# Metaformer layer on eight cores: bias-network inputs on VectorE alone, the first normalisation in halves with sums on TensorE, projections taken early, one GpSimd output

**Trace summary.** One profiled execution on the slowest core, in us unless ns is written; L12 is line 12 of the kernel. 1 busy time (PEld: TensorE's weight loads), 2 busy tenths in 40 slices (PEclk: granted clock), 3 DMA queues, 4 the chain that ended last, 5 costly groups with the idle time before them and its releaser, 6 DMA issues.

```text
span 359.9 us, 4561 instructions; the slowest of 8 cores (356.8 to 359.9 us)
## 1 busy us (share of the span) xinstructions
PE 312.8 (87%) x1720; PEld 125.6 (35%) x1720; DVE 273.0 (76%) x404; ACT 196.2 (55%) x255; POOL 108.9 (30%) x97
## 2 busy tenths in 40 slices
PE   0458967999999998999899999789999999999960
PEld 0117323442332332232232333134355554644450
DVE  6977867779678676987989889754818776599954
ACT  3745430063454374666768777886552665598030
POOL 6804530022022022088702888165002010000005
PEclk9995898999999999999899999999989999999995
DMA  6918999100000894805952800000000000000004
GB/s 119 270 20 205 256 205 202 5 0 0 3 0 1 154 198 83 265 2 110 215 111 82 248 3 0 3 0 2 0 0 2 0 2 0 1 3 0 0 2 175
DMA packets 11942, 26.51 MB, mean 74 GB/s; under 512 B 6864, under 2 KB 8912, under 8 KB 10896
## 3 DMA queue, kind: packets, MB, share of 16 engines
q1 hardware_dynamic: 9328, 23.70, 28.5%
q10 hardware_dynamic: 2592, 2.52, 2.9%
HBM read 24.47 MB, written 1.70 MB: 73 GB/s over the span
## 4 chain that ended last, share of the span: by engine, by line
PE 48%; issue 20%; DMA 9%; ACT 9%; DVE 8%; SPq 2%; ACTq 2%; POOLq 1%; POOL 1%; DVEq 0%
PE acc L701 11%; PE ring L685 8%; DMA bias<-tab 6%; PE ring L635 6%; PE ring L748 5%; PE ring L667 4%; PE ring L655 4%; PE ring L768 3%; ACT zp L885 3%; ACT xn L923 3%; DMA bias<-L_conv_mlp_b 2%; PE acc L592 2%; DVE ring L1072 2%; ACTq L872 1%; POOLq L186 1%
## 5 line engine op out<-in xcount | busy, mean ns | idle before, releaser
L1072 DVE CUSTOM_DVE_ANT_1 ring<-ring,bias 128x1024 f32<-128x1024 f32 x64 | 77.6, 1239 | 11.9 <-PE ring L667 9.8
L885 ACT ACTIVATE zp<-zp 128x1024 f32<-128x1024 f32 x64 | 66.1, 1050 | 22.5 <-issue 10.3
L701 PE MATMUL acc<-zp,v 128*64 128x512 f32 x256 | 68.8, 620 | 2.6 <-ACT zp L885 2.6
L569 POOL TENSOR_TENSOR zp<-zp,bias 128x1024 f32<-128x1024 f32 x16 | 37.8, 2362 | 107.7 <-ACT zp L878 107.7
L1079 DVE TENSOR_TENSOR zp<-ring,bias 128x1024 f32<-128x1024 f32 x48 | 58.0, 1220 | 10.0 <-PE ring L685 8.9
L685 PE MATMUL ring<-qk 64*128 64x512 f16 x384 | 53.8, 382 | 0.5 <-DVE zp L1079 0.2
L667 PE MATMUL ring<-qk 64*128 64x512 f16 x128 | 35.5, 384 | 6.8 <-DVE cm L1072 2.4
L635 PE MATMUL ring<-xn,room 128*128 128x512 f16 x144 | 34.4, 387 | 0.6 <-DVE xn L373 0.6
L768 PE MATMUL ring<-xn,room 128*128 128x512 f16 x144 | 31.7, 379 | 0.0
L685 PEld LDWEIGHTS ring<-qk 64*128 64x128 f16 x384 | 17.1, 95 | 37.2 <-issue 12.5
L878 ACT ACTIVATE zp<-ring 128x1024 f32<-128x1024 f32 x16 | 16.4, 1022 | 18.7 <-PE ring L685 17.0
(11 more groups left out here) (149 smaller groups left out, 438.9 us busy)
## 6 DMA issues: line engine op xcount, KB each, us to landing
bias<-tab SPq DMA_DIRECT2D x14, 952.0 KB, 18.1
room<-L_ffn_W SPq DMA_DIRECT2D x2, 2304.0 KB, 10.5
bias<-tab ACTq DMA_DIRECT2D x2, 952.0 KB, 15.6
room<-L_conv_qkv_w SPq DMA_DIRECT2D x1, 1728.0 KB, 11.7
t<-x SPq DMA_DIRECT2D x3, 512.0 KB, 7.8
out<-t SPq DMA_DIRECT2D x4, 256.0 KB, 2.5
qk<-L_conv_proj_w SPq DMA_DIRECT2D x2, 288.0 KB, 5.1
out<-t ACTq DMA_DIRECT2D x2, 256.0 KB, 2.1
```

Source lines behind the costliest of these rows:

```text
L569: nc.gpsimd.tensor_tensor(scores, scores, score_bias(u, j), ALU.add).then_inc(S["pool_added"], 1)
L701: last = nc.tensor.matmul(acc[SEAT * hh:SEAT * (hh + 1), f, :], v[:, j, 2 * p + hh, :], zp[:, (u * NT + j) % Z, hh, :], start=first, stop= ...
L885: nc.scalar.activation(probs(u, j), probs(u, j), ACT.Exp, scale=SCALE).then_inc(S["p_ready"], 1)
L1072: nc.vector.tensor_tensor_reduce(out=image(buf[:, :]), in0=image(buf[:, :]), in1=max_bias(u, hh, i), scale=1.0, scalar=-3.0e38, op0=ALU.ad ...
```

**Old kernel.**

| before | |
|---|---|
| time, median of 3 (lowest, highest) | 361.31 us (360.42, 361.47) |
| profiled execution, its time | 361.72 us |
| span of its slowest core (all: 356.8 to 359.9) | 359.9 us |
| busy: TensorE, VectorE, ScalarE, GpSimd | 87%, 76%, 55%, 30% |
| TensorE busy in 66 to 100, 100 to 200, 200 to 300, 300 to 345 us | 33.3, 96.6, 95.7, 43.9 us |
| granted TensorE clock in 0 to 20, 20 to 33, 33 to 45, 66 to 100 us | 1.00, 0.79, 0.80, 1.00 |
| loads of the bias from the table, 952 KB each | 16 |
| from issue to landing of an output store, ScalarE's queue | 2.1 us |

**Computes.**

```python
# x: (8, 384, 32, 32); 8 heads of 48, n = 1024 tokens of one image
x = x + conv(_ln_c(x))              # _ln_c: (v - mean) / sqrt(var + 1e-6) over the 384 channels
t = to_tokens(x)
t = t + ffn(_ln_t(t))
...
def conv(x):                        # attention
    qkv = tokens @ qkv_w + qkv_b
    attn = einsum('bhnd,bhmd->bhnm', q * 48 ** -0.5, k) + relative_bias   # (8, 1024, 1024)
    out = einsum('bhnm,bhmd->bhnd', softmax(attn), v) @ proj_w + proj_b
def relative_bias():                # a network of one hidden layer on the offsets of two positions
    rel = (coords[:, None] - coords[None]) / 31
    return transpose(gelu(rel @ mlp_w1 + mlp_b1) @ mlp_w2 + mlp_b2)       # 192 hidden, 8 heads
def ffn(x):                         # twice: weights replaced by signs in 5 row groups, y = x @ W.T + b,
    ...                             # y * 128 / (max|y| + 1e-5), clipped; a gelu between the two
```

**Modification.** The pre-activations are laid out as six chunks of 128 partitions by 1024 (four of the first 128 hidden units, two that hold the last 64 twice, for two stretches of rows) instead of eight of 96 by 1024, all made by VectorE. x is loaded in halves of 512 tokens, and means, squares, deviations and normalised halves follow one another, half by half. The channel sums and sums of squares of the first normalisation are no longer made by VectorE: TensorE adds the three channel blocks in PSUM. The low weight parts move from GpSimd (with a VectorE pass ahead) to VectorE in one operation. The projections' first halves are cut into three parts that start as their operands come, the table's products stand in `PE_ORDER` too, and projections of later pairs stand earlier. The loads for the query and key weights come in three pieces; the bias of the first pair comes with the rows for unit 0 first, all on SyncE's queue. TensorE begins with 20 products that nobody reads. GpSimd makes one of the six output additions instead of two.

```diff
+HEAD_ROWS = HT // 2 * PITCH
+HIDDEN = ((0, 0), (0, 1), (0, 2), (1, 0), (0, 3), (1, 1))
+WARM = 20
...
 PE_ORDER = order("""
-    qkh0.0 qkh1.0 qkh0.1 qk0.0 qk1.0 qk0.1 m0.0 m0.1 m0.2 m0.3 v0 m0.4 m0.5 m0.6 m0.7 v1 ct0 m1.0 m1.1 v2 s0.0 s0.1
-    s0.2 s0.3 m1.2 qkh1.1 m1.3 qk1.1 v3 m1.4 s0.4 m1.5 pv0.0 m1.6 m1.7 pv0.2 s0.5 pv0.1 ct1 s0.6 m2.0 qkh0.2 m2.1
...
+    ta0 ta1 mean0.0 ta2 tb0 ta3 mean0.1 var0.0 tb1 rstd0.0 qka0.0 qka1.0 qka0.1 qkb0.0 qkb1.0 qkb0.1 var0.1 qkc0.0
+    qkc1.0 rstd0.1 qkc0.1 qk0.0 qk1.0 qk0.1 v0 v1 m0.0 m0.1 qkh1.1 qk1.1 m0.2 v2 m0.3 m0.4 m0.5 m0.6 qkh0.2 m0.7
+    qk0.2 qkh1.2 qk1.2 ct0 qkh0.3 qk0.3 m1.0 qkh1.3 qk1.3 m1.1 v3 m1.2 s0.0 s0.1 s0.2 s0.3 m1.3 m1.4 pv0.0 s0.4 m1.5
...
-SHARED_OUTS = (2, 4)
-OWN_OUTS = (0, 1, 3, 5)
+SHARED_OUTS = (2,)
+OWN_OUTS = (0, 1, 3, 4, 5)
...
+    def load_bias(eng, p, first, end, done):
+
+        for r in range(RT):
+            src = bass.AP(tab.tensor, tab.offset + 2 * p * PTS + r * PITCH + first, [[1, WD], [PTS, 2], [1, end - first]])
+            eng.dma_start(bias[r * WD:(r + 1) * WD, p % 2, :, first:end], src).then_inc(done, 16)
...
-            load_bias(sp, 0, range(RT // 2))
-            load_bias(sp, 1, range(RT))
+            load_bias(sp, 0, HEAD_ROWS, ROW, bias_in[0])
+            load_bias(sp, 0, 0, HEAD_ROWS, bias_rest)
+            load_bias(sp, 1, 0, ROW, bias_in[1])
...
         def means(ln, f):
             buf, done = taken(pe, ("mean", ln, f))
-            pe.wait_ge(S["xs_ready"], (2 * ln + f + 1) * (KC - 1))
-            nc.tensor.matmul(buf[:, 0:HALF], mean_w[:, :], xs[ln][f], start=True, stop=True).then_inc(done, 1)
+            if ln == 0:
+                for k in range(KC):
+                    pe.wait_ge(x_in[f][k], 16)
+                    last = nc.tensor.matmul(buf[:, 0:HALF], mean_w[:, :], t[:, k, half(f)], start=k == 0, stop=k == KC - 1)
+                last.then_inc(done, 1)
+                return
...
         def variances(ln, f):
...
+            squares = range(1 if ln else KC)
+            for k in squares:
+                if ln == 0:
+                    pe.wait_ge(S["sq_ready"], f * KC + k + 1)
+                for i in range(HT2):
+                    at = f * HALF + i * P
+                    last = nc.tensor.matmul(buf[:, i:i + 1], sq[ln][:, k, at:at + P], mean_w[:, 0:1],
+                                            start=ln == 1 or k == i == 0,
+                                            stop=ln == 1 or (k, i) == (KC - 1, HT2 - 1))
...
+        def project_part(s, p, part):
+
+            buf, _ = taken(pe, ("qk", s, p)) if part == 0 else (tiles[PLACE["qk", s, p][0]], None)
+            at = (s * PAIRS + p) * P
+            for n, (w, x_s, k) in enumerate(terms):
+                if n // KC != part:
+                    continue
...
+                nc.tensor.matmul(buf[:, half(0)], w[:, k, at:at + P], xn[:, x_s, k, half(0)],
+                                 start=n == 0, stop=n == len(terms) - 1)
...
-        pe.wait_ge(S["consts"], 3)
-        pe.wait_ge(S["mlp2_in"], 16 * (RT + 1))
-        for c in range(TCH):
-            table_chunk(c)
...
+        pe.wait_ge(S["consts"], 1)
+        keep_clock(WARM)
...
+        for q in range(len(HIDDEN) - 1):
+            hidden_out(q)
+        for k in range(KC):
+            square(0, 0, k)
+        hidden_out(len(HIDDEN) - 1)
+        act.wait_ge(S["consts"], 3)
+        deviation(0, 0)
...
+        def hidden_inputs(q):
+            b, n = HIDDEN[q]
+            whole = [P, CY, PITCH]
+            nc.vector.tensor_tensor(pre[q], at_y[b][:, n * CY:(n + 1) * CY].unsqueeze(2).to_broadcast(whole),
+                                    at_x[:, b, :].unsqueeze(1).to_broadcast(whole), ALU.add).then_inc(S["pre_ready"], 1)
...
+        def low_weights(k, a):
+            src, high, low = weight_views(k, a)
+            dve.wait_ge(S["wh_ready"], PARTS.index((k, a)) + 1)
+            nc.vector.scalar_tensor_tensor(out=low, in0=src, scalar=WS, in1=high, op0=ALU.mult, op1=ALU.subtract)\
+                .then_inc(S["wl_ready"], 1)
+
+        positions(0)
+        for q in range(3):
+            hidden_inputs(q)
+        positions(1)
+        for q in range(3, 5):
+            hidden_inputs(q)
+        for k in range(KC):
+            centred(0, 0, k)
+        hidden_inputs(5)
+        for k in range(KC):
+            centred(0, 1, k)
+        dve.wait_ge(S["b2_in"], 16 * RT)
+        table_out(0)
+        inverse(0, 0)
+        table_out(1)
```

More of the change, by code:

```diff
@@ L90 @@
[L90 to L94, removed]
@@ L118 @@
[L118 to L122, removed]
@@ L150, in bank_of @@
     return at if n < len(PIECES) - 1 else slice(at.start - HALF, at.stop - HALF)
-WITH_TILE = ("qkh", "v", "m", "ct", "s", "rb", "gsum", "lot", "pa", "pb", "mean", "var", "rstd", "ot", "fa", "fb", "gam")
+WITH_TILE = ("qka", "qkh", "v", "m", "ct", "s", "rb", "gsum", "lot", "pa", "pb", "mean", "var", "rstd", "ot", "fa", "fb", "gam")
 def ring_places():
     places, uses, count = {}, [0] * (RING + 2), [0, 0]
-    for step in FIRST + PE_ORDER + LATE:
+    for step in PE_ORDER + LATE:
         if step[0] not in WITH_TILE:
             continue
-        small = step in (("ot", LAST), ("rb", LAST)) or step[0] in ("mean", "var", "rstd") and step[1:] == (1, 1)
+        small = step in (("ot", LAST), ("rb", LAST), ("var", 0, 1), ("rstd", 0, 1)) or \
+            step[0] in ("mean", "var", "rstd") and step[1:] == (1, 1)
         slot = RING + count[1] % 2 if small else count[0] % RING
-        places[("qk", *step[1:]) if step[0] == "qkh" else step] = (slot, uses[slot])
+        places[("qk", *step[1:]) if step[0] in ("qka", "qkh") else step] = (slot, uses[slot])
         uses[slot] += 1
@@ L249, in program @@
     CH = 2 * HALF
[L250 to L253, removed]
+    hid = [made[:, q * CH:(q + 1) * CH] for q in range(len(HIDDEN))]
+    pre = [qk_flat[:, q * CH:(q + 1) * CH].rearrange("p (y x) -> p y x", x=PITCH) for q in range(len(HIDDEN))]
     tab_s = zp_flat[:, 4 * N:4 * N + 2 * HALF].rearrange("p (r n) -> p r n", r=2)
[L255 to L262, removed]
+    CY = CH // PITCH
+    small = made[:, len(HIDDEN) * CH:]
+    counts, steps = (small[:, (PITCH + 2 * CY) * n:(PITCH + 2 * CY) * (n + 1)] for n in range(2))
+    small = small[:, 2 * (PITCH + 2 * CY):]
+    at_x = small[:, 0:2 * PITCH].rearrange("p (b n) -> p b n", b=2)
+    at_y = [small[:, 2 * PITCH:3 * PITCH], small[:, 3 * PITCH:3 * PITCH + 2 * CY]]
+    small = small[:, 3 * PITCH + 2 * CY:]
+    w1c = small[:, 0:4].rearrange("p (b k) -> p b k", b=2)
+    small = small[:, 4:]
+    b1c = small[:, 0:2]
+    b2c = small[:, 2:3]
+    w2p = small[:, 4:4 + 2 * 32].rearrange("p (a n) -> p a n", a=2)
     wp = qk_flat[:, 2 * N:2 * N + PAIRS * C].rearrange("p (k n) -> p k n", n=C)
@@ L269, in program @@
           qk_flat[:, KC * N:2 * KC * N].rearrange("p (k n) -> p k n", n=N)]
-    xs = [[zp_flat[:, KC * N + f * HALF:KC * N + (f + 1) * HALF] for f in range(2)],
-          [room[:, PAIRS * C + FK * C // 2:raw_cols][:, 0:HALF]] * 2]
+    xs = room[:, PAIRS * C + FK * C // 2:raw_cols][:, 0:HALF]
     fold = xn[:, :, :, :].rearrange("p s k n -> p (s k n)").bitcast(F32)[:, raw_cols // 2:raw_cols // 2 + BLOCK * FOLD]\
@@ L299, in program @@
     S = {n: sem("s_" + n) for n in names}
-    x_in = [sem(f"x_in{k}") for k in range(KC)]
-    pre_ready = [sem(f"pre_ready{i}") for i in range(2)]
+    x_in = [[sem(f"x_in{f}{k}") for k in range(KC)] for f in range(2)]
+    wqkv_in = [sem(f"wqkv_in{k}") for k in range(KC)]
+    bias_rest = sem("bias_rest")
+    mlpb_in = sem("mlpb_in")
     raw_in = [sem(f"raw_in{i}") for i in range(2)]
@@ L309, in taken @@
         eng.wait_ge(free[slot], c + 1)
-        if slot >= RING and c == 0:
-            eng.wait_ge(S["osb_ready"], UNITS - 1 + slot - RING)
+        if slot >= RING:
+            if c == 0:
+                eng.wait_ge(S["tab_ready"], slot - RING + 1)
+            elif c == 1:
+                eng.wait_ge(S["osb_ready"], UNITS - 1 + slot - RING)
         return tiles[slot], ready[slot]
@@ L376, in program @@
     FOLDS = FK // BLOCK * 5
[L377 to L383, removed]
     def probs(u, j):
@@ L399, in program, with load_x, save_table @@
     block = es.enter_context(nc.Block())
-    def load_bias(eng, p, parts):
-        for r in parts:
-            src = bass.AP(tab.tensor, tab.offset + 2 * p * PTS + r * PITCH, [[1, WD], [PTS, 2], [1, ROW]])
-            eng.dma_start(bias[r * WD:(r + 1) * WD, p % 2, :, :], src).then_inc(bias_in[p], 16)
+    def load_bias(eng, p, first, end, done):
+        for r in range(RT):
+            src = bass.AP(tab.tensor, tab.offset + 2 * p * PTS + r * PITCH + first, [[1, WD], [PTS, 2], [1, end - first]])
+            eng.dma_start(bias[r * WD:(r + 1) * WD, p % 2, :, first:end], src).then_inc(done, 16)
+    def load_x(eng, f):
+        for k in range(KC):
+            eng.dma_start(t[:, k, half(f)], x_v[:, k, half(f)]).then_inc(x_in[f][k], 16)
+    def save_table(eng, parts):
+        for c in parts:
```

(175 more changed lines are left out.)

145 lines of the change are left out of this document (66 added, 79 removed).

**Outcome.** Run time went up by 6.7%.

The changed kernel takes 385.62 us (median of 4, 382.2 to 386.8) against 361.31 us before, a ratio of 1.0668 (95% interval 1.0632 to 1.0704): 24.3 us slower, where 9.3 us faster was forecast. The profiled execution took 386.37 us, its slowest core 384.6 us; the other cores end between 372.5 and 383.6 us, a spread of 12 us where before it was 3 us.

What follows compares the result with a forecast made beforehand. The prediction took a preparation chain to bound the kernel up to about 66 us and TensorE after it; 8 us from the front and 1.3 us from the tail made 361.3 less 9.3, 352 us, range 346.5 to 357.5.

Steps and rivals of the forecast that it cites:

- the sum: Whole kernel: 8 us from the front and 1.3 us from the tail, so 361.3 less 9.3 is 352 us.
- what the preparation wins: Preparation up to about 66 us: some 9 us won, passing nearly whole to the end, 8 us allowed to arrive.
- the saving of the table: Front, bias table: expected to be saved at about 19 us instead of 22.
- the first projections: Front, TensorE: nine of their matmuls start when x's first half is normalised, by about 21 us, some 14 us sooner.
- the first row maximum: End of the front: expected at about 47 us instead of 50.5, with two value projections of about 3 us each behind it.
- the table products run as the hidden chunks come: Front, TensorE: products follow each chunk, where before they waited until 14.3 us and took 7.0 us in one block.
- Six pre-activations on VectorE alone: Front, VectorE: six operations at an estimated 1.2 us each, 7 us in place of 10.
- The added variance products: Front, TensorE: 24 products instead of 8, which cost 3.4 us, so about 7 us more.
- The strongest contrary way: First scores' bias still arrives last, through one queue, behind extra variance products: about 364 us; slower given 0.04.
- The tail: End of the program: GpSimd adds one output tile, not two; VectorE's fifth addition sets the end, estimated gain 1.3 us.
- the forecast gain of the front: Front up to the first row maximum: 3.5 plus 6, some 9 us won, 8 of it arriving at the end.

**Why the prediction was wrong.**

**The main cause was outside the sum: a small transfer now follows a large one.** The forecast took the stage after the first 66 us as bound by TensorE and let what the preparation wins pass to the end nearly whole. That step failed. The change also gives every engine a new order, and in ScalarE's new list the softmax sums of the third of the eight attention units (unit 2) are sent just behind the load of the fourth pair's bias. Issued 1.5 us after 3.8 MB of loads began, they landed 20.9 us later; VectorE stood 15.6 us at their reciprocal and TensorE 14.3 us. TensorE's granted clock in the 10 us around its restart was 0.50, and 0.66 in the next 10 us, where before it was 1.00. The stretch with this stall is 13.1 us longer than before, more than half of the 24.7 us. It is shown from both sides: holding the bias load back until the sums had landed brought the changed kernel from 385.62 to 376.13 us, and moving that one step in the list of the kernel before took it from 361.16 to 383.75 us. That GpSimd's weight sums made the hole is ruled out: with them behind its score additions VectorE still waited 16.7 us. A lower clock from the start is no explanation either: the kernel before, which has none of the change's new front, got the same hole from the one word.

**The front was late, not early.** The prediction put the saving of the table at 19 us, the first projections at 21 us and the first row maximum at 47 us; on the slowest core they came at 30.8, 33.8 and 62.7 us. (The 38.9 us that it gives for the first projections of the kernel before is the longest piece of the chain; the first of them ran at 35.7 us, and its 14 us are counted from there.) The step that failed is the assumption that the table products run as the hidden chunks come. They waited for the second-layer weights, which ScalarE issues after four other small loads, with x's loads under way on SyncE's queue: the products could begin at 11.2 us on the best core and at 15.4 us on the worst. With the table now first in TensorE's list, means and variances waited too. With the network's loads ahead of x the table began by 9.4 us on every core, and the time fell by 4.6 us with the stall still there, by 8.3 us (376.13 to 367.84 us) on top of the bias held back.

**The prices: one right, one too high, one left out.** Six pre-activations on VectorE alone took 7.1 us, as estimated. The added variance products were put at 7 us more; they took 5.8 us in place of 3.4, so 2.4 us more. The means, now three blocks added by TensorE, took 7.5 us in place of 2.0, and were not in the sum at all. No run took these products out again.

**The later bias loads are waited for longer.** The strongest contrary way was the first scores' bias arriving last; that did not happen, the first row maximum waited for the projections. What did happen is that VectorE waits 2.2 to 3.7 us for the third pair's bias (by core) where all waits for bias after 66 us were 0.5 to 1.8 us before. The later pairs' projections are now taken early, so less work may lie between the release of a bias buffer and its next use; this is read from waits and was not isolated by a run.

**The tail gained half of what was put down.** From the end of the last partial maximum to the end of the program it takes 11.2 us instead of 11.8, 0.6 us in place of 1.3. Three scalings by VectorE, for most of which GpSimd's one addition runs beside them, take 2.40 us, 0.8 us each, where one took 0.54.

**What is left.** With the loads ahead of x and the sums sent earlier the kernel takes 364.5 us, 1.04% (0.77 to 1.30%) above the kernel before. So these two edits undo 21.1 of the 24.3 us. Of the forecast gain of the front a part was then there, and it did not last. The first row maximum comes at 53.4 to 56.6 us, not at 47. At the transposed maxima of unit 3, up to which both kernels have made all projections, the median core is 3.2 us ahead of the kernel before (136.4 against 139.6 us); at unit 7 it is 0.9 us ahead (226.3 against 227.2 us), and at the end level (358.3 us in both), in an execution that was the fastest of its five. How the last 3 us divide among the added products, the bias waits and the new order stays open.

**What to carry to other kernels.**

When a list of steps is made anew, check every small transfer that an engine waits for against the large loads issued near it, not only the work of the engines: a few KB behind some MB cost 9.5 us in one kernel and 22.6 us in the other, and one word in a list decided it. Work put ahead in an in-order list inherits the wait of what stands first in it, so load that operand first, ahead of the big input. And when work is moved to the front, look whether the loads that it covered later still have as much work to hide behind; here the waits for them grew.

**What the runs showed of the hardware.**

A small transfer on ScalarE's queue was held up by large loads on SyncE's: the median sums landed 2.0 us after issue, those behind the bias loads up to 20.9 us after. The DMA view of the changed kernel's slowest core shows both queues (queue: packets, MB, share of 16 engines; q1 carries SyncE's loads, q10 ScalarE's). From 173.7 us, when the sums were issued, to 180.9 us it has packets of q1 alone; then from 182 to 190 us of both:

```profile
q1 hardware_dynamic: 112, 1.46, 97.2%
...
q1 hardware_dynamic: 143, 1.69, 102.3%
q10 hardware_dynamic: 143, 0.00, 1.9%
```

(The share counts a packet whole in the window in which it starts, so it can pass 100%.) So for 7.2 us no packet of the sums moved, for a reason that these rows do not show, and after that the two queues moved as many packets as each other. From 182 to 190 us one packet of SyncE's took 8 us x 16 x 1.023 / 143 = 0.92 us of one engine. The Trainium skill, page "DMA: Bandwidth & Descriptors", section "Queues, rings and completion order", says that each DMA engine takes turns between its queues, a packet at a time. The trace agrees: 143 packets of each queue in those 8 us. The sums are 288 packets (the same view from 173.7 to 195.4 us), 18 for each engine if they are spread evenly, so at 0.92 us a turn they need about 16 us, an estimate; with the 7.2 us that is more than the 20.9 us measured, and the last turns were shorter (399 packets of q1 from 191 to 195 us). A late landing need not cost anything: in the kernel before the slowest sums took 11.7 us to land, and no engine waited for them.

The cores of one run differ by when the first loads land and by the granted clock after that. Two cores of the changed kernel, TensorE's first table products, then the windows 10 to 20 and 30 to 40 us (the granted clock is the third number from the end):

```profile
15.43 1.94 PE L605 MATMUL acc<-bias 128*32 128x512 f32 x8 [6.14 <-DMA bias<-L_conv_mlp_w]
...
10.00:20.00 10.00, 4.57 (x11) 1.38 (x12) 2.82 (x4) 3.67 (x4) 0.00 (x0) 0.71 0.90 258
30.00:40.00 10.00, 7.48 (x29) 3.40 (x29) 6.86 (x12) 7.13 (x11) 1.15 (x1) 0.57 0.24 47
```

```profile
11.17 1.07 PE L605 MATMUL acc<-bias 128*32 128x512 f32 x8 [2.30 <-DMA bias<-L_conv_mlp_w]
...
10.00:20.00 10.00, 8.83 (x35) 2.72 (x36) 5.32 (x6) 5.04 (x7) 0.00 (x0) 1.00 0.76 191
30.00:40.00 10.00, 10.00 (x55) 6.29 (x56) 3.86 (x7) 1.63 (x4) 0.00 (x0) 0.83 0.91 195
```

Core 3 (above) idled 6.1 us after the 20 opening products and had a granted clock of 0.71, a mean of the two levels 1.2 and 2.4 GHz; core 2 idled 2.3 us and was at 1.00 in that window, that is 2.4 GHz. A load that lands 4.3 us later became a first row maximum 9.3 us later (64.7 against 55.5 us).
